# Query side of an attention block: row maxima laid 64 columns apart, and the low part of the normalised input on GpSimd

**Trace summary.** The page is one execution under the profiler, slowest core; times in us unless marked ns, Lnnn a source line. Parts: engine busy times, 40 slices in busy tenths (PEclk is TensorE's granted clock), DMA queues, the critical chain, the costliest instruction groups (busy, mean ns, idle before and its releaser), DMA issues. The chain is left out here.

```text
span 747.9 us, 17919 instructions
## 1 busy us (share of the span) xinstructions
PE 690.3 (92%) x6736; PEld 353.2 (47%) x6736; DVE 606.0 (81%) x973; ACT 489.8 (65%) x885; POOL 377.6 (50%) x328
## 2 busy tenths in 40 slices
PE   6999999999977777799999988999999999987997
PEld 2454545554545555444444434444444444443643
DVE  7888788978745767669999859899999999986455
ACT  4878866676715666576776716787787887874440
POOL 2000009999943575441221317776776777752224
PEclk9999999999999999999999999999999999999999
DMA  6234546556335223014244220000000000015606
GB/s 172 82 126 163 197 158 169 132 150 174 80 82 122 71 76 82 10 35 80 54 79 72 55 39 1 1 2 1 1 2 1 1 2 1 1 30 85 113 1 226
DMA packets 92601, 54.73 MB, mean 73 GB/s; under 512 B 76964, under 2 KB 76964, under 8 KB 92516
## 3 DMA queue, kind: packets, MB, share of 16 engines
q1 hardware_dynamic: 91764, 53.06, 28.0%
q10 hardware_dynamic: 752, 0.52, 0.3%
HBM read 32.00 MB, written 4.19 MB: 48 GB/s over the span
## 5 line engine op out<-in xcount | busy, mean ns | idle before, releaser
L1453 POOL TENSOR_TENSOR query_qn<-query_eq,query_rq 128x1024 f32<-128x1024 f32 x64 | 121.9, 1904 | 52.4 <-DVE query_rq L1387 50.5
L695 ACT ACTIVATE keys_ek<-keys_psK,keys_mk 128x512 f32<-128x512 f32 x128 | 86.8, 683 | 37.5 <-DVE keys_mk L545 35.6
L545 DVE TENSOR_REDUCE keys_mk<-keys_psK 128x2 f32<-128x1024 f32 x64 | 77.9, 1218 | 16.2 <-PE keys_psK L754 15.9
L1378 DVE TENSOR_REDUCE query_mq<-query_psQ 128x16 bf16<-128x1024 f32 x64 | 75.4, 1177 | 4.3 <-PE query_psQ L1541 4.2
L1384 DVE TENSOR_REDUCE query_lq<-query_eq 128x16 f32<-128x1024 f32 x64 | 77.2, 1207 | 1.8 <-ACT query_eq L1472 1.7
L1472 ACT ACTIVATE query_eq<-query_psQ 128x1024 f32<-128x1024 f32 x64 | 65.1, 1017 | 19.0 <-PE query_psQ L1554 19.0
L1563 PE MATMUL query_psX<-all_ident,query_qn 128*128 128x128 f32 x512 | 70.8, 282 | 0.4 <-ACT query_qT L1479 0.4
L765 PE MATMUL keys_psT<-all_ident,keys_ek 128*128 128x128 f32 x512 | 70.8, 282 | 0.0
L777 PE MATMUL keys_psG<-keys_eT,keys_cT 128*64 128x512 f32 x256 | 69.0, 617 | 1.0 <-issue 0.9
L765 PEld LDWEIGHTS keys_psT<-all_ident,keys_ek 128*128 128x128 f32 x512 | 55.5, 142 | 28.2 <-issue 20.0
L1479 ACT ACTIVATE query_qT<-query_psX 128x1024 f32<-128x1024 f32 x64 | 65.4, 1022 | 1.1 <-PE query_psX L1563 1.1
(11 more groups left out here) (283 smaller groups left out, 1473.9 us busy)
## 6 DMA issues: line engine op xcount, KB each, us to landing
all_ring<-in_L_ffn_w_down_dram SPq DMA_DIRECT2D x8, 688.0 KB, 4.7
all_ring<-in_L_ffn_w_gate_dram SPq DMA_DIRECT2D x10, 512.0 KB, 4.7
all_ring<-in_L_ffn_w_up_dram SPq DMA_DIRECT2D x10, 512.0 KB, 3.9
all_x_res<-in_x_dram SPq DMA_DIRECT2D x4, 1024.0 KB, 6.5
att_ctx_n<-in_ctx_dram SPq DMA_DIRECT2D x16, 256.0 KB, 3.2
out_dram<-all_x_res SPq DMA_DIRECT2D x16, 256.0 KB, 2.2
all_cf<-in_ctx_dram SPq DMA_DIRECT2D x15, 256.0 KB, 2.7
att_w_nat<-in_L_ffn_W_dram SPq DMA_DIRECT2D x4, 256.0 KB, 4.5
```

Of the source, the lines that this page charges most:

```text
L545: dve.tensor_reduce(mk[:, c, :], psK[c % 2][:, :, :], X, ALU.max, negate=True).then_inc(mk_ok, 1)
L695: act.activation(ek[t % 2][b][:, c, :], psK[c % 2][:, b, :], ACT.Exp, bias=mk[:, c, b:b + 1], accum_out=le[t % 2][:, b, c:c + 1]).then_inc ...
L1378: dve.tensor_reduce(mq[g % 2][:, :, 0:HEADS], psQ[g % 2][:, :, :].rearrange("p b (h d) -> p b h d", d=D), X, ALU.max, negate=True).then_in ...
L1453: pool.tensor_tensor(qn[m % 2][:, :, :], eq[m % 3][:, :, :], rq[m % 2][:, :].unsqueeze(2).broadcast_to([P, 2 * HEADS, D]), ALU.mult).then_ ...
```

**Starting point.**

| what | value |
|---|---|
| time, median of 3 runs | 748.6 us (746.2 to 752.27) |
| the profiled execution: span | 747.9 us |
| TensorE, VectorE, ScalarE, GpSimd busy over the span | 92%, 81%, 65%, 50% |
| granted TensorE clock | full speed from 460 us to the end |
| one tile of the steady query stage, from the normalisation of x at 582.38 us to the next at 596.22 us | 13.84 us |
| exponential L1472, mean of one | 1017 ns |
| copy of the turned queries L1479, mean of one | 1022 ns |
| copy of the transposed maxima L1485, mean of one | 267 ns |
| maxima L1378 and sums L1384 on VectorE, mean of one | 1177 and 1207 ns |
| normalisation L1453 on GpSimd, mean of one | 1904 ns |

**Task.**

```python
qh = jnp.einsum('bcn,oc->bon', q, Wq).reshape(b, HEADS, DIM_HEAD, -1)   # q = layernorm(x), HEADS = 8, DIM_HEAD = 64
kh = jnp.einsum('bcn,oc->bon', k, Wk).reshape(b, HEADS, DIM_HEAD, -1)
vh = jnp.einsum('bcn,oc->bon', v, Wv).reshape(b, HEADS, DIM_HEAD, -1)
qh = jax.nn.softmax(qh, axis=-2) * SCALE          # softmax over the 64 channels of a head
kh = jax.nn.softmax(kh, axis=-1)
context = jnp.einsum('bhdn,bhen->bhde', kh, vh)
out = jnp.einsum('bhde,bhdn->bhen', context, qh)
out = jnp.einsum('bcn,oc->bon', out.reshape(b, HIDDEN, -1), Wo) + bo[None, :, None]
norm = jnp.maximum(jnp.sqrt(jnp.sum(out * out, axis=1, keepdims=True)), 1e-12)
return out / norm * g * np.sqrt(DIM)
```

**Patch.** The maxima of the two batches are written 64 columns apart (the rest of the tile stays zero), so that their transpose has 128 rows and the fold takes 64 rows for each batch, the same halves as the queries. The low part moves from VectorE to GpSimd, in the third slot of a tile, ahead of that slot's normalisation.

```diff
-        mq = [s.sb(f"mq{p}", [P, 2, 32], BF16) for p in range(2)]
-        mT = [s.sb(f"mT{p}", [D, P], BF16) for p in range(2)]
+        mq = [s.sb(f"mq{p}", [P, 2, D], BF16) for p in range(2)]
+        mT = [s.sb(f"mT{p}", [P, P], BF16) for p in range(2)]
...
-        psR = s.ps("psR", [D, P], BF16)
+        psR = s.ps("psR", [P, P], BF16)
...
         def _(dve):
-            def low(t):
-                wait(dve, q_ps, NC * (t - 1))
-                query_low(dve, k, t)
-
...
-                if c == 2 and is_tile(t + 1):
-                    low(t + 1)
...
         def _(pool):
...
+            def low(t):
+                query_low(pool, k, t)
+
             for g in range(LAST):
                 t, c = g // NC, g % NC
                 if c == 0 and is_tile(t + 1):
                     normed(t + 1)
                 if c == 1 and is_tile(t + 1):
                     high(t + 1)
+                if c == 2 and is_tile(t + 1):
+                    low(t + 1)
...
             def fold(g):
                 pe.wait_ge(mT_ok, g + 1)
                 for b in range(2):
-                    rows = slice(32 * b, 32 * b + 32)
-                    mm = pe.matmul(psQ[g % 2][:, b, :], mT[g % 2][rows, :], k.ind[rows, :], start=False, stop=True,
+                    mm = pe.matmul(psQ[g % 2][:, b, :], mT[g % 2][HALF[b], :], k.ind[HALF[b], :], start=False, stop=True,
                                    skip_group_check=True)
                 mm.then_inc(f_ps, 1)
```

**Forecast.** The prediction took a cycle through TensorE and ScalarE to set the steady tile's pace. The move counted almost nothing; the fold's 0.27 us per tile times 16 gave 4.3 us, so 748.6 - 4.3 = 744.3 us, range 736 to 749.5 us.

**After the run.** The edit hardly moved the run time (-0.37%).

The changed kernel takes 745.97 us (median of 20 runs, 742.14 to 750.12) where the kernel before takes 748.3 us in as many runs (745.92 to 752.27). The ratio is 0.9963, with a 95% interval from 0.9945 to 0.9982: faster by 1.3 to 4.1 us. The profiled execution after has a span of 747.3 us against 747.9 us; one execution of each says little about so small a difference, since the stages ahead of the query stage, whose code is the same, ended 2.24 us later in it. What follows therefore measures the query stage from its own first transpose of the maxima.

The account below looks back on a forecast made before the run.

Parts of the forecast that it names:

- VectorE is not on the cycle of a steady tile: Steady query stage: a tile's 13.84 us cycle closes through TensorE and ScalarE, with VectorE hardly behind though busy 19.68 of 20 us.
- The move alone gives almost nothing: Low part moved from VectorE to GpSimd: by the steady cycle, this alone was to give almost no gain.
- The fold 0.09 us sooner in three slots of four, 0.27 us per tile: Fold behind the query products: 64 rows on both sides removes 0.09 us in three slots, 4.3 us over 16 tiles.
- 1.56 us off VectorE, 1.16 us onto GpSimd: Low part, per tile: VectorE loses 1.56 us of work, GpSimd takes about 1.16 us in idle time before the third slot's normalisation.
- a low part that comes too late for the next tile: GpSimd's low part delays the next tile's queries some 0.3 us per tile, about 753 us; any slower result over 1% had 0.07.
- VectorE paces every tile after all: Steady tiles: VectorE sets the pace, 0.9 us per tile comes free, at most about 14 us gain; no chance of its own given.

**Why the prediction came out near, and which of its steps failed.**

The prediction said 744 us, between 736 and 749.5 us; the changed kernel took 745.97 us. The gain was forecast at 4.3 us, all of it from the fold, the product that adds the maxima onto the queries; it measured 2.3 us by the medians (interval 1.3 to 4.1). That the time came out this near is in part luck: a gain that the sum had at nothing, 1.2 us, made up for a part of what the fold did not bring.

**The main cause.** By the traces, one execution of each kernel, about 1.2 us of the gain comes from the low part leaving VectorE, in the first two of the 16 tiles alone, and about 0.9 us from the 64-row layout of maxima and fold in the steady tiles. The first: with and without the low part on VectorE, the fold being 64 rows in both, the first eight slots (quarters of a tile) take 25.02 and 23.85 us (1.17 us). With a 32-row fold in both they take 25.10 and 23.84 us (1.26 us); in the first of these, idle products filled TensorE's wait and the clock stayed full. In the first tile VectorE, busy with the low part, held up the maxima of the fourth slot, and TensorE stood for 1.6 us; with the low part on GpSimd the step from the third transpose of the maxima to the fourth falls from 3.95 to 2.49 us. The second: from the ninth transpose of the maxima to the 61st, 179.93 us before and 179.05 us after, 0.07 us in each of 13 tiles; with the 64-row layout alone it is 179.32 us, with the low part moved alone 179.92 us. The sum of 2.1 us lies in the measured interval of 1.3 to 4.1 us. The timed runs do not divide it: either half of the change alone took 747.6 us, with ratios to the kernel before of 0.9979 (0.9952 to 1.0005) for the 64-row layout and 0.9976 (0.9956 to 0.9996) for the move. In the profiled execution of before, a lowered clock (1.2 in place of 2.4 GHz) behind this stall added about 1.15 us more; it did not fall in the kernel with the 64-row fold alone, which has the same stall.

**"VectorE is not on the cycle of a steady tile": right.** With only the low part moved, VectorE's busy time fell from 19.68 to 18.75 us in 20, and the tile stayed at 13.84 us. A busy share of 98% had stood beside a cycle that closes through TensorE and ScalarE: second fold, exponential, copy of the turned queries, copy of the maxima, third fold, 2.68 us before and 2.69 us after.

**"The move alone gives almost nothing": wrong, at the start.** Moving the low part gave the 1.2 us above. The steady cycle was taken for all 16 tiles. In the first tile no output products exist yet, TensorE has slack of its own, and the low part stands in VectorE's order ahead of the sums and so ahead of the next maxima. The row that shows it, TensorE's wait of 1.61 us for the maxima at 453.91 us, was in the trace before; the prediction read only the stretch from 580 us.

**The fold 0.09 us sooner in three slots of four, 0.27 us per tile: wrong in the changed kernel, where the fold gains in two.** Where the copy of the maxima is ready, the fold's weights are now loaded ahead, and 0.31 us becomes 0.21 to 0.22 us: these are the folds of a tile's first and last slots. The second slot's fold gained nothing (0.31 and 0.33 us), because ScalarE's copy of the maxima now ends last there, as it did in the third slot alone before. And a term was missing: laying the maxima 64 columns apart also turns their transpose from a product of 128 rows x 64 columns into one of 128 x 128. Behind the output products (128 x 64) its weight load is then no longer ahead of it, and the step from the first output product to the transpose grows from 1.77 to 1.87 us, in two slots of four. Behind the sum of squares (128 x 128) the load is now ahead, and 0.96 us becomes 0.86 us, in one slot.

From the first transpose of a tile to the second fold the tile gains 0.18 us (4.03 to 3.85), 0.1 us of it by a fold and 0.1 us by the transpose behind the sum of squares. From the second fold to the third it gains nothing, and from there to the next tile's first transpose it loses 0.11 us (7.13 to 7.24), two transposes against one fold: 0.07 us net. With the same maxima transposed by two products of 64 columns each, so that the transpose keeps its shape, three folds of four start 0.22 us behind the query product, that last stretch is 7.03 us and the tile 13.56 us, 0.28 us under before. So the 0.27 us is what the fold is worth alone; the price that the diff puts beside it, a changed shape of the transpose, was left out.

The Trainium skill, "TensorEngine Tiling (Array Packing)", Key Properties, says that a change of the tiling mode, though not of the tile alone, drains TensorE. The trace agrees on both sides: the fold gained 0.1 us where the change of rows ahead of it went away, and the transpose lost 0.1 us where a change of columns came in and gained 0.1 us where one went away.

**"1.56 us off VectorE, 1.16 us onto GpSimd": the second right, the first only gross.** The low part, the remainder of the normalised input, takes 1.16 us on GpSimd. VectorE's final scaling of a tile went from 1.53 to 1.99 us, so that VectorE is about 1.1 us a tile lighter. It did not matter, since VectorE was off the cycle.

**The rival, a low part that comes too late for the next tile, did not occur:** no wait of TensorE's queries for it stands among the waits after. The other rival, that VectorE paces every tile after all, fell with the tile of 13.84 us when only the low part was moved.

**What to carry to other kernels.**

Read the first and last tiles of a pipeline on their own: an engine that is off the steady cycle can be the one that is awaited while the pipeline fills, and ending one stall there (3.95 to 2.49 us between two transposes) gave more, 1.2 us, than the change gave in 13 steady tiles, 0.9 us. When a change alters the shape of one product of TensorE, list the shapes of all products in issue order, since the changes of rows or columns measured here, where the load was not held up by something else, each put the next product back by about 0.1 us; a shape that matches one neighbour can break the match with another. Put a gain beside the slots that can take it, slot by slot, before multiplying by the number of tiles.

**What the hardware showed that was not expected.**

- A transpose of 128 columns as two products of 64 takes no longer than one (0.23 us for both, in the records). It starts 0.1 us sooner behind the output products of 64 columns (1.76 and 1.87 us) and 0.1 us later behind the sum of squares of 128 columns (0.95 and 0.86 us).
- The two VectorE operations of this stage with two inputs in SBUF, the low part and the scaling, end 0.55 us after the GpSimd normalisation that runs beside them, whatever their start; in these traces they do so every time. Before, the low part (587.34 us, length 1.54) ran beside a normalisation that ended at 588.33 us and ended itself at 588.88 us; after, the scaling (589.13 us, length 2.03) ran beside one that ended at 590.62 us, and ended at 591.16 us. With GpSimd idle the low part had taken 0.66 us (432.80 us, before). So a price of such an operation read beside GpSimd work is in large part waiting. The Trainium skill, "SBUF — State Buffer", Who interferes with whom, has VectorE operations with two SBUF inputs and GpSimd operations that read SBUF exclude each other for a whole instruction; the trace agrees.
